# A fused layernorm, attention and mixture-of-experts layer on eight cores: other places for layernorms, loads and expert units

**Trace summary.** One profiled execution on the slowest core, in us unless ns is written; L12 is line 12 of the kernel. 1 busy time (PEld: TensorE's weight loads), 2 busy tenths in 40 slices (PEclk: granted clock), 3 DMA queues, 4 the chain that ended last, 5 costly groups with the idle time before them and its releaser, 6 DMA issues.

```text
span 758.6 us, 11591 instructions; the slowest of 8 cores (735.3 to 758.6 us)
## 1 busy us (share of the span) xinstructions
PE 623.7 (82%) x3336; PEld 308.0 (41%) x3336; DVE 328.2 (43%) x930; ACT 238.0 (31%) x608; POOL 91.8 (12%) x140
## 2 busy tenths in 40 slices
PE   1769499699889777276899999985969879988996
PEld 0536254344333323133455446433424334435442
DVE  4534533533226545145436345442542455754311
ACT  2453533431043434224222121220323435542200
POOL 3110100110111111012001120110001001111021
PEclk9969899999898889596999999997999999999999
DMA  8944195584679689986922988789255979773223
GB/s 177 224 119 65 56 166 88 113 138 77 165 140 171 118 194 182 80 188 126 195 46 42 140 175 116 135 110 201 60 100 87 176 134 187 176 139 85 42 71 109
DMA packets 119228, 97.00 MB, mean 128 GB/s; under 512 B 95728, under 2 KB 95744, under 8 KB 119168
## 3 DMA queue, kind: packets, MB, share of 16 engines
q0 software_dynamic: 24896, 71.34, 42.6%
q1 hardware_dynamic: 94272, 24.92, 26.1%
HBM read 79.21 MB, written 16.78 MB: 127 GB/s over the span
## 4 chain that ended last, share of the span: by engine, by line
PE 50%; DMA 20%; DVE 12%; issue 8%; ACT 6%; SPq 2%; DVEq 1%; ACTq 0%; POOLq 0%; POOL 0%
PE PS L589 25%; DMA PT<-Pb 11%; PE PS L633 10%; PE PS L656 4%; PE PS L637 4%; DMA HT<-hse 3%; PE PS L667 3%; ACT Pb L906 3%; DVE bns L720 3%; DMA XN<-xn_tm 3%; DMA Wqk<-x 2%; PE PS L602 2%; SPq L426 2%; DVE xn_tm L737 1%; PE PS L704 1%
## 5 line engine op out<-in xcount | busy, mean ns | idle before, releaser
L589 PE MATMUL PS<-Wgu,XN 128*128 128x512 bf16 x768 | 174.3, 386 | 4.4 <-DVE hse L798 4.4
L798 DVE SCALAR_TENSOR_TENSOR hse<-sil,gate,PS 128x128 bf16<-128x128 bf16 x256 | 76.1, 343 | 159.8 <-ACT sil L860 141.8
L633 PE MATMUL PS<-W,HT 128*128 128x512 bf16 x560 | 131.1, 388 | 1.5 <-DVE res L812 1.5
L860 ACT ACTIVATE sil<-PS 128x256 bf16<-128x256 f32 (+1 forms) x192 | 64.0, 349 | 203.8 <-PE PS L589 177.6
L589 PEld LDWEIGHTS PS<-Wgu,XN 128*128 128x128 bf16 x768 | 75.4, 99 | 96.2 <-issue 11.6
L906 ACT ACTIVATE Pb<-PS,nmx 128x128 bf16<-128x128 f32 (+3 forms) x128 | 66.1, 524 | 119.7 <-DVE nmx L829 64.1
L633 PEld LDWEIGHTS PS<-W,HT 128*128 128x128 bf16 x560 | 55.4, 100 | 67.3 <-issue 7.5
L829 DVE TENSOR_REDUCE nmx<-PS 128x2 f32<-128x256 f32 (+1 forms) x64 | 51.0, 817 | 47.6 <-PE PS L686 47.5
L812 DVE TENSOR_TENSOR res<-PS,res 128x512 f32<-128x512 f32 x64 | 42.5, 686 | 62.0 <-PE PS L637 38.6
L656 PE MATMUL PS<-XN,Wqk 128*128 128x512 bf16 x256 | 65.3, 414 | 3.6 <-DMA XN<-xn_tm 3.6
L589 PE MATMUL PS<-Wgu,Wo 128*128 128x512 bf16 x256 | 61.4, 393 | 0.1
(11 more groups left out here) (73 smaller groups left out, 540.7 us busy)
## 6 DMA issues: line engine op xcount, KB each, us to landing
res<-x POOLq DMA_DIRECT2D x32, 512.0 KB, 6.8
out<-res POOLq DMA_DIRECT2D x32, 512.0 KB, 3.7
XF<-x POOLq DMA_DIRECT2D x22, 512.0 KB, 7.2
Wqk<-wqk POOLq DMA_DIRECT2D x16, 512.0 KB, 8.3
Wgu<-wgu POOLq DMA_DIRECT2D x4, 1024.0 KB, 17.2
Wv<-wv POOLq DMA_DIRECT2D x4, 1024.0 KB, 11.8
Wqk<-x POOLq DMA_DIRECT2D x6, 512.0 KB, 7.4
W<-w POOLq DMA_DIRECT2D x1, 2560.0 KB, 29.9
```

What stands on the lines that cost most here:

```text
L589: ins = t_.matmul(PS[:, b, 0:nk], xn[:, ci, :], w[:, ci, k0:k0 + nk], start=(ci == 0), stop=(ci == CI - 1))
L633: ins = t_.matmul(PS[:, h, :], ht[:, k, :], W3[:, k, cols], start=(k == 0), stop=(k == NB - 1 and not 0 <= attended < 4))
L798: ins = v.scalar_tensor_tensor(h[:, 128 * k:128 * (k + 1)], s[:, 128 * k:128 * (k + 1)], gate[:, n % 16, e:e + 1], PS[:, b, 256 + 128 * k: ...
L860: s.activation(out=sil[:, i % 4, 0:nk], in_=PS[:, b, 0:nk], func=AF.Silu).then_inc(a_sil, 1)
```

**Timings so far.**

| what | us |
|---|---|
| median of 3 runs (762.86 to 767.04) | 763.37 |
| the profiled execution: its own time | 760.16 |
| its span on the slowest core, core 7 | 758.6 |
| spans of the eight cores | 735.3 to 758.6 |
| TensorE matmuls busy (82% of the span) | 623.7 |
| VectorE busy (43%) | 328.2 |
| ScalarE busy (31%) | 238.0 |
| GpSimd busy (12%) | 91.8 |

**Task.**

```python
xn = layernorm(x)                                   # rows of C = 1024
x + attention(xn) + ffn(xn)
# attention: rows 0, 4, 8, ... of each stretch of 2048 rows (512 rows), 16 heads of 64, causal,
#            q, k, v = xn @ w_in.T + b_in; softmax; out @ w_out.T + b_out; other rows get 0
# ffn:       silu(xn @ ws1) * (xn @ ws2) @ ws3                      (shared expert, 256 wide)
#            + sum over 8 experts of w_e * (silu(xn @ w1[e]) * (xn @ w2[e])) @ w3[e]   (128 wide)
#            w_e: softmax of xn @ wr, the top 6 kept and divided by their sum
```

**Modification.** The batches of layernorm become single tiles for 0 to 7 and from 16 on, and pairs for 8 to 15. The square root of ScalarE becomes a step of its own, `ln_sd`, which stands one or more units behind `ln_stat`, with `ln_norm` and `xt` behind it. Tiles 0 to 7 are loaded at the start by SyncE, 4 and 5 into the place of Wv and 6 and 7 into that of res, and go through the shared expert ahead of all routed units. Tiles 8 to 15 follow at fixed units. The weights of the routed experts are loaded behind x, W3 and the residual tiles in the first part. In the first attention no layernorm is left: tiles 16 and 17 come at the first two `down` steps, the others one for each tile from 12 to 25. Wo is loaded in eight parts, four of them in the first attention, and the V weights for the second attention are loaded at tile 21 in place of in the first attention. The hidden values s0 and s1 of tiles 4 to 7 lie in the place of Pb.

```diff
@@ -34,7 +34,7 @@
 NWQK = 2
 
 
-BATCH = [(0,), (1,), (2,), (3,)] + [(n, n + 1) for n in range(4, NTILE, 2)]
+BATCH = [(n,) for n in range(8)] + [(n, n + 1) for n in range(8, 16, 2)] + [(n,) for n in range(16, NTILE)]
 BATCH_OF = {n: k for k, b in enumerate(BATCH) for n in b}
 
 
@@ -70,99 +70,91 @@
         yield ("pnorm", seg, hp, 2)
         yield ("pnorm", seg, hp, 3)
         yield ("down", fill + hp)
-        if seg == 0 and hp in (1, 4):
-            yield ("ln_stat", BATCH_OF[16 + 2 * (hp == 4)])
-        if seg == 0 and hp in (2, 5):
-            yield ("ln_norm", BATCH_OF[16 + 2 * (hp == 5)])
+        if seg == 0 and hp % 2 == 1:
+            yield ("wo", hp // 2)
+def first_steps():
+    for n in range(8):
+        yield ("ln_stat", n)
+        yield ("ln_sd", n)
+        if n == 1:
+            yield ("ln_norm", 0)
+        if n > 0:
+            yield ("ln_norm", n)
+        if n == 1:
+            yield ("xt", 0)
+        if n > 0:
+            yield ("xt", n)
+        if n >= 2:
+            yield ("gu", n - 2, "s0") if n < 6 else ("gu", 2 * n - 12, "s1")
+        if n == 5:
+            yield ("rank", 0)
+        if n >= 6:
+            yield ("gu", 2 * n - 11, "s1")
+        if n == 6:
+            yield ("gate", 0)
+    for n in range(4, 8):
+        yield ("gu", n, "s0")
+        if n < 6:
+            yield ("ht", n - 4, "s1")
+    yield ("ht", 2, "s1")
+    yield ("rank", 1)
+    units = [("gu", n, "s1") for n in range(4, 8)]
+    units += [("gu", n, u) for u in (0, 1) for n in range(8)]
+    units += [("gu", n, "s0") for n in range(8, 12)] + [("gu", n, "s1") for n in range(8, 12)]
+    units += [("gu", n, u) for u in (0, 1) for n in range(8, 12)]
+    units += [("gu", n, u) for u in (2, 3) for n in range(12)]
+    after = {
+        0: [("ht", 3, "s1"), ("gate", 1)],
+        9: [("ln_stat", BATCH_OF[8])], 11: [("ln_sd", BATCH_OF[8])], 12: [("ln_norm", BATCH_OF[8]), ("ln_stat", BATCH_OF[10])],
+        14: [("xt", 8), ("ln_sd", BATCH_OF[10])], 15: [("xt", 9), ("ln_norm", BATCH_OF[10])],
+        18: [("xt", 10)], 19: [("xt", 11)],
+        23: [("rank", 2)], 24: [("gate", 2)],
+        37: [("ln_stat", BATCH_OF[12])], 39: [("ln_sd", BATCH_OF[12])], 40: [("ln_norm", BATCH_OF[12])],
+        43: [("xt", 12)], 44: [("xt", 13), ("ln_stat", BATCH_OF[14])], 46: [("ln_sd", BATCH_OF[14])],
+        47: [("ln_norm", BATCH_OF[14])], 50: [("xt", 14)], 51: [("xt", 15)],
+    }
+    waiting = []
+    for m, (_, n, u) in enumerate(units):
+        yield ("gu", n, u)
+        if waiting and waiting[0][0] <= m - 4:
+            yield ("ht", *waiting.pop(0)[1])
+        if by_pe(n, u):
+            waiting.append((m, (n, u)))
+        yield from after.get(m, ())
 
 
 def steps():
 
-    yield ("ln_stat", 0)
+    yield from first_steps()
     for n in range(4):
-        if n < 3:
-            yield ("ln_stat", n + 1)
-        yield ("ln_norm", n)
-        yield ("xt", n)
-    yield ("w", "u1")
-    yield from shared_steps(0)
-    yield ("ht", 0, "s1")
-    for n in range(4):
-        yield ("gu", n, 0)
-        if n < 3:
-            yield ("ht", n + 1, "s1")
-        if n % 2 == 0:
-            yield ("ln_stat", BATCH_OF[4 + n])
-            yield ("ln_norm", BATCH_OF[4 + n])
-        else:
-            yield ("xt", 3 + n)
-            yield ("xt", 4 + n)
-        if n > 0:
-            yield ("ht", n - 1, 0)
-    yield ("ht", 3, 0)
-    yield ("w", "u2")
-    yield from shared_steps(1)
-    yield ("ht", 4, "s1")
-    for n in range(4, 8):
-        yield ("gu", n, 0)
-        if n < 7:
-            yield ("ht", n + 1, "s1")
-        if n > 4:
-            yield ("ht", n - 1, 0)
-    for n in range(8):
-        yield ("gu", n, 1)
-        yield ("ht", 7, 0) if n == 0 else ("ht", n - 1, 1)
-        if n in (1, 3):
-            yield ("ln_stat", BATCH_OF[7 + n])
-            yield ("ln_norm", BATCH_OF[7 + n])
-        if n in (2, 4):
-            yield ("xt", 6 + n)
-            yield ("xt", 7 + n)
-    yield ("ht", 7, 1)
-    yield ("w", "u3")
-    yield ("w", "w3")
-    yield from shared_steps(2)
-    yield ("ht", 8, "s1")
-    for u in (0, 1):
-        for n in range(8, 12):
-            yield ("gu", n, u)
-            if u == 0 and n < 11:
-                yield ("ht", n + 1, "s1")
-            if n > 8:
-                yield ("ht", n - 1, u)
-            elif u == 1:
-                yield ("ht", 11, 0)
-    for n in range(12):
-        yield ("gu", n, 2)
-        if n == 0:
-            yield ("ht", 11, 1)
-        if n in (2, 6):
-            yield ("ln_stat", BATCH_OF[12 + (n == 6) * 2])
-            yield ("ln_norm", BATCH_OF[12 + (n == 6) * 2])
-        if n in (4, 8):
-            yield ("xt", 12 + (n == 8) * 2)
-            yield ("xt", 13 + (n == 8) * 2)
-    yield ("w", "att0")
-    for n in range(12):
-        yield ("gu", n, 3)
-    for n in range(4):
+        if n < 2:
+            yield ("ln_stat", BATCH_OF[16 + n])
         yield ("down", n)
+        if n < 2:
+            yield ("ln_sd", BATCH_OF[16 + n])
+            yield ("ln_norm", BATCH_OF[16 + n])
     yield from attention_steps(0, 4)
-    yield ("w", "wo")
     for g in range(3, 7):
         yield from shared_steps(g)
         if g == 3:
             yield ("av", 0, 7)
         for n in range(4 * g, 4 * g + 4):
+            if g == 3:
+                yield ("wo", 4 + n % 4)
             for u in range(4):
                 yield ("gu", n, u)
-                if g > 3 and n % 2 == 0 and u == 0:
-                    yield ("ln_stat", BATCH_OF[n + 4])
-                if g > 3 and n % 2 == 0 and u == 2:
-                    yield ("ln_norm", BATCH_OF[n + 4])
+                if n < 26 and u < 3:
+                    yield (("ln_stat", "ln_sd", "ln_norm")[u], BATCH_OF[n + 6])
             if g in (4, 5):
                 yield ("down", n - 4)
+            if n == 21:
+                yield ("wv", 2)
     yield from attention_steps(1, 20)
     yield from shared_steps(7)
     yield ("av", 1, 7)
@@ -188,12 +180,13 @@
         TR_NO[(_st, *_at)] = len(TR_NO)
 
 
 NHS = 4
 NHE = 8
 H_AT = {}
 for _n, _u in GU_NO:
     if _u == "s1":
-        H_AT[(_n, _u)] = ("s", sum(k[0] == "s" for k in H_AT.values()) % NHS)
+        H_AT[(_n, _u)] = ("p" if 4 <= _n < 8 else "s", _n % NHS)
     elif _u != "s0":
         H_AT[(_n, _u)] = ("e", sum(k[0] == "e" for k in H_AT.values()) % NHE)
 for _n in range(NTILE):
@@ -314,7 +307,11 @@
         XFalt = Wqk[:, :, :, :].rearrange("p s c k -> p (s c k)").bitcast(F32)
         PTflat = PT[:, :, :, :].rearrange("p s b q -> p (s b q)")
 
+        XFalt2 = Wv[:, :, :].rearrange("p c k -> p (c k)").bitcast(F32)
         def xf(n):
+            if 4 <= n < 8:
+                return XFalt2[:, C * (n - 4):C * (n - 3)] if n < 6 else res[:, n - 6, :]
             k = n % 4 if n < 16 else n % 2
             return XF[:, k, :] if k < 2 else XFalt[:, C * (k - 2):C * (k - 1)]
 
@@ -330,7 +327,7 @@
 
         def h_at(n, u):
             kind, k = H_AT[(n, u)]
-            return (hss if kind == "s" else hse)[:, k, :]
+            return {"s": hss, "e": hse, "p": Pb[:, 0].rearrange("p c h k -> p c (h k)")}[kind][:, k, :]
 
         def h_block(u):
             return 8 if u == "s1" else 2 * u
@@ -350,7 +347,7 @@
             return A(nc.semaphore(name))
 
 
-        d_x0 = [sem(f"d_x0{i}") for i in range(4)]
+        d_x0 = [sem(f"d_x0{i}") for i in range(8)]
         d_x = [sem(f"d_x{i}") for i in range(4)]
         d_xt = [sem(f"d_xt{i}") for i in range(2)]
         d_h = {("s", i): sem(f"d_hs{i}") for i in range(NHS)}
@@ -402,18 +399,18 @@
         a_tr = sem("a_tr")
 
         def wait_x(eng, n):
-            if n < 4:
+            if n < 8:
                 eng.wait_ge(d_x0[n], 16)
             elif n < 16:
-                eng.wait_ge(d_x[n % 4], 16 * (n // 4))
+                eng.wait_ge(d_x[n % 4], 16 * (n // 4 - 1))
             else:
-                eng.wait_ge(d_x[n % 2], 16 * (3 + (n - 16) // 2 + 1))
+                eng.wait_ge(d_x[n % 2], 16 * (2 + (n - 16) // 2 + 1))
 
         with nc.Block() as block:
 
             @block.sync
             def _(sy):
-                for n in range(4):
+                for n in range(8):
                     sy.dma_start(out=xf(n), in_=x_of(n)).then_inc(d_x0[n], 16)
 
                 for st, *at in steps():
@@ -471,7 +468,6 @@
                     gp.dma_start(out=Wgu[:, u].rearrange("p (a b) k -> p a b k", a=4),
                                  in_=dwgu[u].rearrange("a p b k -> p a b k")).then_inc(d_wgu[u], 16)
 
-                load_wgu(0)
                 gp.memset(ident[:], 1.0).then_inc(g_const, 1)
                 gp.memset(cmask[:], 0.0).then_inc(g_const, 1)
                 gp.memset(tie[:], 0.0).then_inc(g_const, 1)
@@ -487,9 +483,6 @@
                 gp.affine_select(
                     tie[:], tie[:], pattern=[[1, E], [-1, E]], compare_op=ALU.is_ge,
                     fill=TINY, base=-1, channel_multiplier=0).then_inc(g_const, 1)
```

(46 more changed lines are left out.)

**Effect.** Faster: a run takes 5.4% less time than it did.

With the change the kernel took 731.9 us (median of 4 runs, 719.29 to 791.24) against 765.2 us for the kernel before beside it (median of 4). The ratio to before is 0.9457, 95% interval 0.9326 to 0.9587: 5.4% faster, some 41 us. The medians hold all runs; the ratio compares only runs in the chip's undisturbed, faster state (two of the four with the change, three of the four before), and goes further down than the medians do. The profiled execution took 719.29 us, its span on the slowest core (7) is 717.6 us against 758.6 us.

The account below looks back on a forecast made before the run. TensorE was taken to bound the kernel wherever it has work, with time to win in its holes: 22 + 5 + 8 + 3 + 9 = 47 us, less 4 us, gives 43 us saved, so 720 us, range 702 to 741 us.

Parts of the forecast that it names:

- 22 us from spreading the layernorms' chain: Front: of 45.3 us waits for normalized tiles ahead of the transposes, spreading the chain over several units saves 22 us.
- 5 us from the clock: Front: two stretches with holes, clock 0.75 and 0.74, have matmuls 7 us shorter at full clock; 5 us counted.
- 3 us at the first down steps: First down steps: TensorE's waits of 3.7 us go, counted as 3 us saved.
- the tight stretch: Front, 20 to 45 us: eight layernorms outpace the shared units' cover; most of some 11 us of surviving waits lie here.
- Its rival: Start: eight x tiles and late routed weights stall TensorE until about 60 us, Wo delays probability transposes: 768 us; slower, 0.03.
- The first attention: 8 us: First attention: transposes and loads of four layernorm tiles and V weights leave, parts of Wo come in; 8 us saved.
- The wait of 15.3 us for a transposed probability tile: First attention: one TensorE wait, named beside the 8 us counted for layernorm tiles and V weights leaving the stage.
- the 24.7 us of waits for exponentials: First attention: TensorE's waits for exponentials are the attention's own chain and stay; no saving counted.
- The other feared thing: First attention: Wo parts hold up the probability transposes, part of the slower case at 768 us; chance of slower 0.03.
- The middle: 9 us: Between the attentions: waits for XN transposed by DMA, 8.7 and 3.6 us, shrink with the longer lead; 9 us saved.
- The 4 us taken off for ten more square roots with table loads: Whole kernel: 4 us subtracted from the saving for ten more square roots with table loads and loads that crowd elsewhere.

**Why the prediction was right, and where it was not.**

The forecast was 720 us, faster by 43 us, within 702 to 741 us. Measured were 731.9 us as a median and a ratio of 0.9457, which on 763.4 us is 722 us. The total was right; its parts were not, and that they came out even was luck. The forecast rested 30 of its 47 us on the front, which became 5 us longer, and 17 us on the two stages that gave 43 us.

**The main cause of the gain** is that work of other stages left the first attention (24.7 of the 38 us by which the eight cores' median span fell, where the front took back 4.8 us) and that the layernorms between the attentions run further ahead, one tile at a time (18.1 us). With the layernorms, the V weights and the Wo load back at their old places the first attention took 150.0 us again, as in the kernel before (148.6), where the changed kernel takes 123.9. With only the middle layernorms back at their old places the middle took 212.5 us, as before (213.0), where the changed kernel takes 194.9.

**The front: 22 us from spreading the layernorms' chain, 5 us from the clock, 3 us at the first down steps.** This step failed for tiles 0 to 7. The forecast took each layernorm's chain (statistics, square root, normalization, transpose) as spread over several units which would cover it. That is so from tile 8 on, and there it held: the waits ahead of the transposes of tiles 8 to 15 fell from 18.0 to 0.56 us. But in `first_steps()` the four links of tiles 0 to 7 follow each other directly, also where "The change" says that the square root stands one or more units behind the statistics, and the one or two shared units stand between two tiles. There they are in the same in-order engines' way: VectorE can't start the next tile's statistics before it has finished the unit's product, which waits for TensorE, for a table load of 1.28 us and for silu; then the square root needs its own table load. The turn takes 9.5 to 12 us for each of tiles 4 to 7 with 3 to 5 us of TensorE's work in it, though all eight tiles of x had landed by 25.5 us. The waits for tiles 3 to 7 rose from 10.0 to 36.5 us, so that the whole wait ahead of the transposes rose from 45.3 to 52.2 us instead of falling to 23, and TensorE's idle time in the front from 52.4 to 59.3 us on the slowest core. The matmuls of the front took 8.7 us less at a granted clock of 0.98 in place of 0.91, more than the 5 us counted, and the 3.7 us at the first down steps went, but the longer start took it all: the first attention began at 205.0 us against 200.2 (medians of eight cores).

That the loop is the reason was shown by an order in which the eight layernorms run ahead of all units, without a silu between their square roots, and the same units follow: the first attention began at 170.3 us, and the four executions took 683.37 to 745.13 us (median 695.55). TensorE waited for no weights there. (The order takes the units, the silu's table loads and the direct succession of the links out of the loop at once; what share each has stays open.) Against the 200.2 us of the kernel before that is 29.9 us, just what the forecast had put on the front. So a large gain at the front was a property of the work, but not of this order of it. The forecast had named 20 to 45 us as the tight stretch; it lasted to 75 us. Its rival, that TensorE stands still until about 60 us because of the eight x tiles and the late routed weights, came close in what TensorE did but not in its reason: after 25.5 us TensorE waited for neither.

**The first attention: 8 us.** The direction was right, the size was a third of the truth, and one premise was wrong. The wait of 15.3 us for a transposed probability tile was read as something that would be halved; it vanished on all cores but one, where 1.4 us were left. With the load of V weights put back alone it returned at 10.9 us or more on every core, up to 17.3 us, and the stage took 140.9 us. The wrong premise is that the 24.7 us of waits for exponentials are the attention's own chain and stay. They were 20.4 us in the changed kernel and 35.4 us (another core) when the layernorms alone were put back, which made the stage 143.6 us. Exponentials wait for buffers that the DMA transposes free, and the layernorms' transposes stood ahead of these in one queue: 17.0 of the 35.4 us came right behind them. Another 6.2 us came behind the square roots, whose table load waited 5 us for statistics ahead of exponentials on ScalarE. How the 19.7 us that the layernorms cost the stage split between the two was read from one core's trace, not run. With less idle time the stage's matmuls also ran at a granted clock of 0.92 in place of 0.82 and took 6.1 us less, which the forecast had not counted here. The other feared thing, that the Wo parts hold up the probability transposes, wasn't seen: with four of them in the stage no such wait was longer than 1.4 us.

**The middle: 9 us.** Right in kind, half in size. The waits of 8.7 and 3.6 us for tiles transposed by DMA went entirely, the 5.9 us of other waits in the stage fell to 3.0 us, and the granted clock of the last 60 us, 0.83 and 0.92 in its two halves before, was 1.00 in both. With pairs kept but started six tiles ahead the stage took 201.0 us: 11.5 us are the lead, 6.1 us the single tiles with the square root one unit later (194.9 us).

**The 4 us taken off for ten more square roots with table loads.** The square root's table loads rose from 15 to 25 as said. In the front they stand in the loop, and so in the time that it cost. In the middle they cost less than single tiles gave: with pairs, and six table loads fewer, the stage took 201.0 us, not 194.9. What they cost there by themselves was not measured.

**What to carry to other kernels.**

Work put between the links of a waiting chain covers it only if it doesn't stand in the same in-order queues: write the order down for each engine and look for a cycle from TensorE through ScalarE and VectorE back to TensorE, above all where two activation tables alternate. Check for every tile that the links of its chain are really apart in the order, not only for most. A stage whose chain runs through DMA transposes and one ScalarE function is a bad place for other stages' loads, transposes and functions of another table; here one load of V weights (2 MB of float32) or four layernorms, each alone, cost it 17 to 20 us. And look one step behind a wait: TensorE's wait for an exponential was ScalarE's wait for a transpose. Costs inside such a stage overlapped here, so that undoing one part gave neither its share nor the whole.

**What the runs showed of the hardware.**

The matmuls of the first shared units were slow while the granted clock was recorded at 1.00. The same forms from 20 to 78 us, with busy us and mean ns of one, in the changed kernel:

```profile
L596 PE MATMUL PS<-Wsh,XN 128*128 128x264 bf16 x32 | 7.8, 426 | 4.8 <-DMA Wsh<-wsh 4.8
L596 PE MATMUL PS<-Wsh,XN 128*128 128x256 bf16 x32 | 6.8, 400 | 0.0
```

and with the layernorms ahead of all units:

```profile
L591 PE MATMUL PS<-Wsh,XN 128*128 128x264 bf16 x32 | 5.2, 335 | 0.0
...
L591 PE MATMUL PS<-Wsh,XN 128*128 128x256 bf16 x32 | 3.7, 273 | 0.0
```

Eight matmuls of s0 took 1.97 us between idle times of some 7 us, and eight took 1.06 us where units followed each other (at 77.89 us in the changed kernel); they began 0.22 us apart in the one and 0.11 us apart in the other. With the layernorms ahead, the unbroken run of 64 matmuls that starts at 34.54 us, behind the last transposes, begins at 0.22 us and goes over to 0.11 us. In the windows from 20 to 60 us, which hold all the matmuls of the 264-column form (s0) compared here but those at 77.89 us, the granted clock reads 1.00 in both kernels. (The 256-column ones of the changed kernel stand in the window from 60 to 80 us, where it reads 0.83.) So the record of the granted clock did not tell all of TensorE's speed here; behind idle time the matmuls' own spacing has to be read as well.

The second surprise is how the costs in the first attention overlap: 19.7 and 17.0 us alone, 26.1 us together. The third is how long a DMA transpose can take: 2.7 us with little else under way, 22.2 us behind one load of V weights and what piled up with it.
